# A Flamingo block on one core: early constants, all first normalisations on VectorE, new orders on every engine

## The diff under test

`b2` is loaded by itself, late, and the ten columns of `b1` and gates (`consts`) early; batch 0 of x comes as two halves of 64 partitions, one on SyncE's queue and one on ScalarE's. The loads of x pairs move ahead of those of ctx, and w1 ahead of `ct(1)`. The tanh of the gates becomes ScalarE's first step. The five first normalisations that ran on GpSimd (batches 2, 3, 4, 6, 7) run on VectorE; of the second ones, 0 and 3 move to GpSimd and 6 to VectorE. VectorE makes 7 of the `act_hi` copies instead of 6. The lists of all engines are reordered, and `down(0)` stands after eight units of `up` instead of ten. The renaming of `small` to `consts` and `b2`, and the ends of the lists, are left out here; in them VectorE keeps two normalisations, seven copies and the residuals among the subtractions.

```diff
     PR = 3
-    H_BANK = (5, 1, 0, 6, 7, 2, 3, 5, 1, 0, 2, 3, 5, 1, 0, 2)
-    Q_ON_POOL = (2, 3, 4, 6, 7)
-    Z_ON_VECTOR = (0, 3, 7)
-    HI_ON_VECTOR = (5, 10, 11, 13, 14, 15)
+    H_BANK = (5, 6, 1, 0, 7, 2, 3, 5, 1, 0, 2, 3, 5, 1, 0, 2)
+    Q_ON_POOL = ()
+    Z_ON_VECTOR = (6, 7)
+    HI_ON_VECTOR = (4, 8, 9, 11, 13, 14, 15)
...
-            load_x(0, 0, 1)
+            sp.dma_start(x_sb[0:P // 2, 0:1, :], x[0, 0:P // 2, 0:1, :]).then_inc(x_in[0], 16)
             load_x(1, 1, 2)
             load_c(0)
             load_x(2, 2, 4)
+            sp.dma_start(consts_sb[:, :], consts).then_inc(consts_in, 16)
+            load_x(3, 4, 6)
             load_ct(0)
             load_c(1)
+            sp.dma_start(w1_sb[:, :, :, :], w1).then_inc(w_in[0], 16)
             load_ct(1)
-            sp.dma_start(small_sb[:, :], small).then_inc(small_in, 16)
-            sp.dma_start(w1_sb[:, :, :, :], w1).then_inc(w_in[0], 16)
-            load_x(3, 4, 6)
             load_c(2)
+            load_x(4, 6, 8)
             load_ct(2)
-            load_x(4, 6, 8)
             load_c(3)
             sp.dma_start(w2_sb[:, :, :], w2).then_inc(w_in[1], 16)
+            sp.dma_start(b2_sb[:, :], b2).then_inc(b2_in, 16)
             load_ct(3)
...
             rstd_x(0, 1)
             rstd_x(1, 2)
             rstd_x(2, 4)
-            q_of(2)
-            q_of(3)
+            rstd_x(4, 6)
+            rstd_z(0)
+            z_of(0)
+            z_of(1)
+            rstd_x(6, 8)
+            rstd_z(1)
+            z_of(2)
+            z_of(3)
             bias(0)
-            rstd_z(0)
-            z_of(1)
-            rstd_x(4, 6)
-            q_of(4)
             add_bias(0)
-            rstd_x(6, 8)
-            q_of(6)
-            q_of(7)
-            rstd_z(1)
-            bias(1)
-            bias(2)
-            z_of(2)
-            add_bias(1)
             rstd_z(2)
             z_of(4)
+            bias(1)
+            add_bias(1)
+            z_of(5)
+            bias(2)
+            add_bias(2)
             bias(3)
-            z_of(5)
+            rstd_z(3)
             bias(4)
...
         def _(act_e):
+            act_e.dma_start(x_sb[P // 2:P, 0:1, :], x[0, P // 2:P, 0:1, :]).then_inc(x_in[0], 16)
...
+            gate_tanh()
             sigmoid(0)
             sigmoid(1)
-            gate_tanh()
             sigmoid(2)
             abs_sum(0, 0)
             sigmoid(3)
             abs_sum(0, 1)
             sign(0, 0)
+            sigmoid(4)
             sign(0, 1)
-            sigmoid(4)
+            z_hi(0)
             sigmoid(5)
-            z_hi(0)
+            abs_sum(1, 0)
             sign(1, 0)
             sigmoid(6)
-            abs_sum(1, 0)
             gelu(0)
+            abs_sum(1, 1)
             sigmoid(7)
+            gelu(1)
             act_copy(0)
-            sign(1, 1)
             z_hi(1)
-            abs_sum(1, 1)
-            gelu(1)
             gelu(2)
-            z_hi(2)
             act_copy(1)
             act_copy(2)
+            sign(1, 1)
             gelu(3)
+            act_copy(3)
...
-                dve.wait_ge(x_in[x_of[b]], 16)
+                dve.wait_ge(x_in[x_of[b]], 32 if b == 0 else 16)
...
             stats_x(3)
-            residual1(0)
-            row_sum(0)
-            stats_x1(0)
-            residual1(1)
-            row_sum(1)
-            stats_x1(1)
             stats_x(4)
             stats_x(5)
-            z_of(0)
+            q_of(2)
+            q_of(3)
+            row_sum(0)
+            residual1(0)
+            residual1(1)
+            stats_x1(0)
+            q_of(4)
+            stats_x1(1)
+            q_of(5)
+            row_sum(1)
+            row_sum(2)
+            stats_x(6)
             residual1(2)
-            stats_x(6)
-            row_sum(2)
             stats_x(7)
-            q_of(5)
+            threshold(0)
+            row_sum(3)
+            ternary(0, 0)
+            q_of(6)
             residual1(3)
+            z_lo(0)
             stats_x1(2)
-            row_sum(3)
-            threshold(0)
             stats_x1(3)
-            ternary(0, 0)
-            z_lo(0)
-            z_of(3)
+            q_of(7)
+            ternary(0, 1)
             row_sum(4)
             residual1(4)
+            residual1(5)
+            stats_x1(4)
+            stats_x1(5)
             row_sum(5)
-            stats_x1(4)
-            residual1(5)
-            stats_x1(5)
-            ternary(0, 1)
+            residual1(6)
+            threshold(1)
             row_sum(6)
+            ternary(1, 0)
+            z_lo(1)
+            residual1(7)
+            row_sum(7)
             act_rest(0)
-            residual1(6)
-            z_lo(1)
-            threshold(1)
-            row_sum(7)
-            ternary(1, 0)
-            residual1(7)
             act_rest(1)
             act_rest(2)
-            z_lo(2)
             ternary(1, 1)
             act_rest(3)
             stats_x1(6)
+            z_lo(2)
+            act_copy(4)
             act_rest(4)
+            act_rest(5)
...
             pv(2)
+            scores(4)
             pv(3)
+            mean(0)
+            scores(5)
             z_transposes(0)
-            mean(0)
-            scores(4)
-            scores(5)
             pv(4)
             scores(6)
             pv(5)
             up(0)
+            up(1)
             scores(7)
+            pv(6)
+            mean(1)
             z_transposes(1)
-            pv(6)
-            up(1, probs_done, 8)
+            up(2, probs_done, 8)
             pv(7)
-            up(2, probs_done, 7)
-            mean(1)
-            up(3)
-            z_transposes(2)
+            up(3, probs_done, 7)
             up(4, sum_done, 2)
             up(5, x1_done, 7, sums=7)
+            z_transposes(2)
             up(6, x1_done, 8, sums=8)
             up(7, lo_done, 1)
-            up(8, lo_done, 2)
-            up(9, lo_done, 3)
-            down(0, lo_done, 4)
-            down(1, lo_done, 5)
+            down(0, lo_done, 2)
+            up(8, lo_done, 3)
+            up(9, lo_done, 4)
             up(10, lo_done, 6)
             up(11, lo_done, 7)
+            down(1, lo_done, 5)
             z_transposes(3)
...
```

More of the change, by code:

```diff
@@ L24 @@
 HALF = WCOLS // 2
-SMALL = FC + 2 + N
+CONSTS = FC + 2
 SM_SCALE = float(D) ** -0.5
@@ L38, in flamingo_gated_block @@
     w2: bass.AP,
-    small: bass.AP,
+    consts: bass.AP,
+    b2: bass.AP,
     out: bass.AP,
@@ L68, in flamingo_gated_block @@
         w2_sb = sb("w2_sb", [P, FC, N])
-        small_sb = sb("small_sb", [P, SMALL])
+        consts_sb = sb("consts_sb", [P, CONSTS])
+        b2_sb = sb("b2_sb", [P, N])
         ident = sb("ident", [P, P])
@@ L118, in flamingo_gated_block @@
         warm = nc.const_aps.tensor(1.0, [P, 512], BF16)
-        b1_of = [small_sb[:, j:j + 1] for j in range(FC)]
-        gates = small_sb[:, FC:FC + 2]
-        b2_row = small_sb[:, FC + 2:SMALL]
+        b1_of = [consts_sb[:, j:j + 1] for j in range(FC)]
+        gates = consts_sb[:, FC:CONSTS]
         x_of = [0, 1, 2, 2, 3, 3, 4, 4]
@@ L128, in flamingo_gated_block @@
         w_in = [sem("w1_in"), sem("w2_in")]
-        small_in = sem("small_in")
+        consts_in, b2_in = sem("consts_in"), sem("b2_in")
         ident_zero, ident_one, half_ready, column_ready = (
@@ L235, in bias @@
             def bias(b):
-                pool.wait_ge(small_in, 16)
+                pool.wait_ge(b2_in, 16)
                 pool.wait_ge(tg_done, 1)
                 pool.wait_ge(ctx_sum_done, b + 1)
-                nc.gpsimd.tensor_scalar(x1b[:, b, :], b2_row, tg[:, 1:2], ctx_sum[:, b:b + 1], ALU.mult,
+                nc.gpsimd.tensor_scalar(x1b[:, b, :], b2_sb[:, :], tg[:, 1:2], ctx_sum[:, b:b + 1], ALU.mult,
                                         ALU.add).then_inc(bias_done, 1)
@@ L249, in _ @@
             rstd_x(2, 4)
-            q_of(2)
-            q_of(3)
+            rstd_x(4, 6)
[6 more added lines that the diff above has]
+            z_of(3)
             bias(0)
-            rstd_z(0)
-            z_of(1)
-            rstd_x(4, 6)
-            q_of(4)
             add_bias(0)
-            rstd_x(6, 8)
-            q_of(6)
-            q_of(7)
-            rstd_z(1)
-            bias(1)
-            bias(2)
-            z_of(2)
-            add_bias(1)
             rstd_z(2)
             z_of(4)
+            bias(1)
[3 more added lines that the diff above has]
+            add_bias(2)
             bias(3)
-            z_of(5)
+            rstd_z(3)
             bias(4)
-            add_bias(2)
+            bias(5)
             add_bias(3)
-            rstd_z(3)
-            bias(5)
+            add_bias(4)
             bias(6)
-            z_of(6)
-            add_bias(4)
+            bias(7)
             add_bias(5)
-            bias(7)
             add_bias(6)
@@ L284, in _ @@
         def _(act_e):
+            act_e.dma_start(x_sb[P // 2:P, 0:1, :], x[0, P // 2:P, 0:1, :]).then_inc(x_in[0], 16)
```

(66 more changed lines are left out.)

## The computation

```python
dk = 128
q = layernorm(x)
score = sigmoid(einsum('bdn,bdm->bnm', q, ctx) / sqrt(dk))      # 256 x 256 per batch
x = x + tanh(g_xattn) * einsum('bvn,bnm->bvm', ctx, score)
w1q, w2q = ternary(w1), ternary(w2)   # clip(round(w / mean|w|), -1, 1)
h = gelu(einsum('bsd,fd->bsf', layernorm(x), w1q) + b1)
x = x + tanh(g_ffn) * (einsum('bsf,df->bsd', h, w2q) + b2)
```

## The kernel as it stood

| | |
|---|---|
| median of three runs | 59.76 us |
| the profiled execution, its time | 59.43 us |
| its span in the trace | 57.6 us |
| TensorE busy | 52.6 us (91%) |
| VectorE busy | 40.8 us (71%) |
| ScalarE busy | 33.6 us (58%) |
| GpSimd busy | 28.0 us (49%) |
| subtraction that makes one `act_lo`, on VectorE | 680 ns, 16 of them |
| copy that makes one `act_hi` | 625 ns on ScalarE (10), 683 ns on VectorE (6) |
| granted TensorE clock | 1.00 in every stretch |

### Profiler output for the unedited kernel

How to read it: one execution, slowest core, us unless ns; L and a number is a source line. 1 busy time by engine, 2 the same in 40 slices (tenths; PEclk the granted TensorE clock), 3 DMA queues, 4 the chain that set the end, 5 groups by cost and what they waited for, 6 DMA issues and landing times.

```text
span 57.6 us, 1109 instructions
## 1 busy us (share of the span) xinstructions
PE 52.6 (91%) x351; PEld 45.5 (79%) x351; DVE 40.8 (71%) x96; ACT 33.6 (58%) x69; POOL 28.0 (49%) x59
## 2 busy tenths in 40 slices
PE   4999999978799978999999999999999999999910
PEld 1334776747678848998999999999999999999900
DVE  0074819398999399997789999996992996931130
ACT  4300460899689989696699999946548814000000
POOL 4037089578889895889970009999200000000000
DMA  0799999999930000000000000020002022023102
GB/s 0 188 272 341 413 366 378 388 412 465 381 131 0 0 0 23 0 0 0 0 6 0 0 0 11 0 91 0 0 0 91 0 91 91 0 91 97 65 32 91
DMA packets 3463, 6.50 MB, mean 113 GB/s; under 512 B 385, under 2 KB 1793, under 8 KB 3201
## 3 DMA queue, kind: packets, MB, share of 16 engines
q1 hardware_dynamic: 3456, 6.43, 30.8%
HBM read 5.38 MB, written 1.05 MB: 112 GB/s over the span
## 4 chain that ended last, share of the span: by engine, by line
PE 69%; POOL 11%; issue 10%; DVE 3%; ACT 2%; POOLq 0%; DVEq 0%
PE bank L610 27%; PE bank L595 25%; PE bank L616 8%; PE bank L545 3%; PE bank L557 3%; PE bank L572 3%; POOL rstd L209 2%; POOL q_sb L226 2%; POOL z_sb L232 2%; POOL rstd L220 1%; DVE stats L409 1%; ACT probs L297 1%; DVE z_sb L452 1%; DVE ctx_sum L398 1%; POOL var L215 1%
## 5 line engine op out<-in xcount | busy, mean ns | idle before, releaser
L595 PE MATMUL bank<-zT_hi,t 128*128 128x256 f32 x64 | 16.1, 291 | 0.0
L610 PE MATMUL bank<-t,act_hi 128*128 128x256 f32 x64 | 15.6, 284 | 0.0
L610 PE MATMUL bank<-t,act_lo 128*128 128x256 f32 x64 | 15.5, 283 | 0.0
L595 PE MATMUL bank<-zT_lo,t 128*128 128x256 f32 x64 | 15.5, 280 | 0.0
L322 ACT ACTIVATE bank<-bank,small_sb 128x256 f32<-128x256 f32 x32 | 12.8, 464 | 4.2 <-PE bank L595 3.8
L595 PEld LDWEIGHTS bank<-zT_hi,t 128*128 128x128 f32 x64 | 12.1, 188 | 0.2 <-DVE zT_lo L431 0.2
L610 PEld LDWEIGHTS bank<-t,act_lo 128*128 128x128 f32 x64 | 12.2, 191 | 0.0
L610 PEld LDWEIGHTS bank<-t,act_hi 128*128 128x128 f32 x64 | 12.2, 191 | 0.0
L595 PEld LDWEIGHTS bank<-zT_lo,t 128*128 128x128 f32 x64 | 12.1, 189 | 0.1
L446 DVE TENSOR_TENSOR act_lo<-bank,act_hi 128x512 fp32r<-128x512 f32 x16 | 10.5, 680 | 0.6 <-ACT act_hi L327 0.6
L297 ACT ACTIVATE probs<-bank 128x512 f32<-128x512 f32 x8 | 4.8, 598 | 7.5 <-PE bank L545 7.5
(11 more groups left out here) (39 smaller groups left out, 61.4 us busy)
## 6 DMA issues: line engine op xcount, KB each, us to landing
w_sb<-in_w SPq DMA_DIRECT2D x2, 1024.0 KB, 7.7
c_sb<-in_ctx SPq DMA_DIRECT2D x4, 256.0 KB, 5.2
ctxT<-in_ctx_t SPq DMA_DIRECT2D x4, 256.0 KB, 5.4
out_x<-z_sb SPq DMA_DIRECT2D x8, 128.0 KB, 1.7
x_sb<-in_x SPq DMA_DIRECT2D x3, 256.0 KB, 6.5
x_sb<-in_x SPq DMA_DIRECT2D x2, 128.0 KB, 2.2
small_sb<-in_small SPq DMA_DIRECT2D x1, 133.0 KB, 3.8
```

The costliest lines, as they stand in the source:

```text
L595: mm = nc.tensor.matmul(h_ps[u][:, i * PAIR_T:(i + 1) * PAIR_T], t1[:, j0 + i, c, :], part[:, c, k * PAIR_T:(k + 1) * PAIR_T], start=(c == ...
L610: mm = nc.tensor.matmul(o_ps[b % 2][:, 0:N], part[:, u, at:at + D], t2[:, j, :], start=(j == 0 and n == 0), stop=(j == FC - 1 and n == 1))
```

## On the chip

The kernel now needs 5.0% more time.

The changed kernel takes 62.59 us (median; 62.52 to 63.27) against 59.80 for the kernel before: slower by 2.8 us, ratio 1.050 (95% interval 1.041 to 1.060). The profiled execution took 62.52 us with a span of 60.6.

The account below looks back on a forecast made before the run. TensorE's list up to the first down product, held by VectorE's list, was taken as the bound: 31.1 + 1.9 + 21.9 = 54.9 against 55.5 us, a gain of some 0.6. Predicted time 59.1 us, range 58.2 to 60.1.

Parts of the forecast that it names:

- the fourth subtraction: On VectorE, its new list laid end to end: reached at about 31.1 us, and the first down product waits on it.
- the first down product: On TensorE: waits on VectorE's fourth subtraction, at about 31.1 us, now with eight units of `up` done instead of ten.
- two units of `up`: On TensorE: two units of 0.95 us still to come once the first down product can begin, 1.9 us in the sum.
- the rest of the chain: From the first down product to the chain's end, taken from the kernel before, where it began at 33.59: 21.9 us.
- The forecast's way to a slower kernel: VectorE waits in its new list, fourth subtraction past 32 us, nothing regained: about 60.2 us; chance of slower 0.23.
- The first ternary product: On VectorE, with its threshold moved up and its list laid end to end: at about 14.8 to 16.1 us.
- low part of the first pair's z: On VectorE, after the first ternary product: at about 17.7 us.
- the first up product: On TensorE, after the value product of batch 5: near 18.2 us, one microsecond sooner than 19.17.
- the low part of the second pair: On VectorE, its new list laid end to end: reached at about 26.2 us.
- the forecast 0.6 us: Gain at the end of the chain: 54.9 us against 55.5, some 0.6 us; chance of faster 0.63.
- the split of x and the early gates: At the early loads: they shift only waits that VectorE's list absorbs; no size given.

## Review

### Why the prediction was wrong

**The main cause.** The change is slower by 2.8 us because the second normalisation of batch 5, on GpSimd, was put behind two steps of batch 1 (a bias step and the sum that uses it) and beside VectorE's last ternary product. It ends at 30.43 us. TensorE, which works through its list in order, idles 1.86 us ahead of the third pair's transposes, and its granted clock then falls to the 1.2 GHz level (0.50 from 31 to 33 us). With that one normalisation moved ahead of the two steps, and nothing else undone, the kernel took 59.44 us instead of 62.59: 3.15 us, all of the loss and a little more. With the wait filled with products that nobody reads it took 60.91 us at full clock.

The shares of the wait and of the clock are best read in the profiled executions, from the start of the third value product (that of batch 2) to the start of the last residual, because this leaves out when the early loads land. That stretch took 44.00 us before the change, 45.35 in the changed kernel, 43.80 with the wait filled and 41.82 with the normalisation moved. So the clock costs about 1.5 us and the wait about 2.0, while the other new lists gain 2.2. Ahead of that stretch the changed kernel lost 1.65 us (12.69 - 11.04). Together, 1.5 + 2.0 - 2.2 + 1.65 is the 3.0 us by which its last residual was late (58.04 - 55.04).

**The step that failed.** The forecast added up the end from the fourth subtraction on VectorE at 31.1 us, on which it let the first down product wait, two units of `up` (1.9 us) and the rest of the chain (21.9 us). The first term failed. The subtraction ended at 30.61 us, a little early, but the down product began only at 34.74, because the transposes and two units that stand ahead of it in TensorE's list waited for GpSimd. The other two terms held: from there to the end it took 23.78 us (58.52 - 34.74) against 23.8. The forecast laid VectorE's new list end to end and took it, with TensorE's own list, for all that could hold the first down product; GpSimd was looked at only as the engine that loses work and had no term. But the change also gave GpSimd a new order: in it the pair's two normalisations were split by two steps (0.56 and 0.73 us) instead of one, and the second began at 28.91 us instead of 26.45. The forecast's way to a slower kernel put the wait on VectorE (for w1's sums, the second value tensor or GpSimd's reciprocal deviations) and let the fourth subtraction slip past 32 us, which did not happen; its time, 60.2 us, had no price for a wait of TensorE or for the clock.

**What held, and what did not.** The first ternary product on VectorE was forecast for 14.8 to 16.1 us, which by its length of 1.27 us is its start and its end; it ran from 16.12 to 17.39, 1.3 us late. Its threshold needs a small product of TensorE that began only at 15.39 us, behind the late third value product. The low part of the first pair's z followed at 18.71 instead of 17.7, and TensorE, busy without a gap since the third value product, began the first up product at 19.44 instead of 18.2. VectorE made this up: the low part of the second pair was forecast for 26.2 us and ended at 26.37; the fourth subtraction for 31.1 and ended at 30.61. TensorE was through six units of `up` at 28.8 us. Before the change its fifth unit began only at 27.64, behind the transposes that are still to come here; counting their 0.4 us, it was some 0.3 us ahead. With the normalisation moved, the first down product started at 31.75 us, near the forecast 31.1, and TensorE then ran densely to its end. So a gain was in the new lists: with that fix the kernel took 59.44 us against 59.81 for the kernel before beside it, ratio 0.978 (0.972 to 0.983). The medians are 0.4 us apart and the ratio stands for 1.3 us, with single executions from 58.1 to 60.5 us, so the size of this gain is not settled; the forecast 0.6 us lies between.

**The collision of GpSimd and VectorE.** The normalisation took 1.52 us in place of 0.55 because it began at 28.91 us inside a ternary product of VectorE (28.60 to 30.00). With the ternary product moved behind VectorE's fourth subtraction, the normalisation took 0.56 us, the wait fell to 0.93 us and the kernel took 60.15 us. In the kernel before, the bias step that begins at 26.99 us beside a ternary product has 1.52 us, and no engine waits for it. The Trainium skill, in "GPSIMD Engine Reference", section 8 (Key points), says that GpSimd shares its SBUF interfaces with VectorE and contends with VectorE instructions that have two SBUF inputs. The trace agrees: the ternary product reads two tensors from SBUF, while three subtractions that read one of theirs from PSUM ran beside the previous normalisation and left it at 0.55 us.

**The loads.** The forecast said that the split of x and the early gates shift only waits that VectorE's list absorbs, and it had no term for the new order of the loads. The front was not absorbed: the first value product came at 8.49 us instead of 7.07 and the third at 12.69 instead of 11.04, both right behind their load. That is the 1.65 us above, which takes back most of what the new lists gain behind that product. How much of it is the change and how much the moment at which the loads happen to land stays open, and so does which part of the new loads costs it: in four kernels with the same loads the third value product began at 12.16 to 13.28 us. With the early constants and b2 loaded together in rows of 1064 bytes instead of 40 the first value product came at 9.2 us, no sooner. With the normalisation moved and x of batch 0 loaded in one piece, the kernel took 58.75 us; the third value product came at 12.23 us and the stretch behind it took 41.76 us, as with the split x (41.82), so in these two executions the end moved with that product. With the normalisation moved and the ctx loads ahead it took 59.14 us; the third value product came at 12.06, but the stretch behind it took 42.46. Both times lie within the spread of 59.44 (58.1 to 60.5).

**The split of x** brought nothing by itself: VectorE's first step began at 3.21 us in the changed kernel and at 2.95 before; with x in one piece again it began at 2.94. The Trainium skill, in "DMA: Bandwidth & Descriptors", section "Issuing engines are not separate DMA queues", says that loads issued from several engines run on the same DMA engines and only the time to initiate them is saved. The starts agree in that two issuing engines brought the tile no sooner; why it came later was not tried.

### What to carry to other kernels

When lists of several engines are reordered, check for every engine when each result is wanted by the next one, also on an engine that loses work: a step that nobody waits for must not stand ahead of one that TensorE waits for. Every GpSimd operation in these traces that began inside a ternary product of VectorE (two tensors from SBUF) ended only after that product, so put steps with slack there. A wait of TensorE in its dense part can cost more than its length: here 1.86 us of idle time, with the fall of the clock behind it, cost 3.15 us by the medians and 3.5 in the profiled executions.

### What the runs showed of the hardware that was not expected

- A single hole of 1.86 us in TensorE's work was followed by a granted clock of 0.50 in the profiled execution of the changed kernel, and the mean granted clock was 0.972 in all four. With the early constants and b2 in one load of wide rows the same hole was 1.9 us long, and the mean fell to 0.972 in one execution of four: 63.47 us against 60.66 to 61.38. With the last ternary product moved back and a hole of 0.93 us in the profile, it fell so in one of ten, which took 61.91 us. Why it falls in one kernel each time and in the others seldom was not tried.
- The up products took 0.41 us each at the lower clock and 0.28 at the full one, and followed each other every 0.21 us instead of every 0.12. The Trainium skill, in "TensorE: Matmul & The Clock Gate", section "What's actually happening", says that TensorE is throttled by default and activity releases it; filling the hole with unused products kept the clock at 1.00, which agrees.
- The rate of the loads between 6 and 7 us was 393 GB/s before the change and 176 in the changed kernel, but 348 in the kernel with the wait filled, whose loads are the same; its third value product still came at 12.65 us, against 12.69. So the dip alone does not set that product's start, and with the same loads it moved by 1.1 us from kernel to kernel. The cause was not found.
